# Loading LoRA's shifted weights between quarters of x, and making most products between the turnings of x

### Which function is being tuned?

```python
def reference(x, cond, ...):                       # x: (32, 64, 1024) f32
    c = grouped_conv1d(x, weight, taps=9, groups=4) + cond @ c_weight.T + bias
    lin = lambda x, wq, A, B: x @ tile(wq, (1, 4)).T + (x @ A.T @ B.T) * 0.5
    x = x + lin(silu(lin(c, w1q, a1, b1)) * lin(c, w3q, a3, b3), w2q, a2, b2)   # hidden 2752
    y = mixture_of_8_weights(cond)(x)              # per sample 64x64, MLP and softmax of cond
    x = x + topk_router(y)                         # 64 experts, 8 kept, expert biases mixed
    return x
```

### What was edited?

The load of ashT is issued after the second quarter of x instead of after pairs. Tiles 0 to 3 of the products are issued after the second turning of x, tiles 4 and 5 after the third; one tile is left between the convolution and its turning, and one behind it. For that, a tile waits only for the copies of its own quarter. The products' sums move to PSUM bank 2 and the context's to bank 3. The warm matmuls ahead of everything are 44 instead of 64, go to bank 2, and alternate between two places in it.

```diff
-WARM = 64
+WARM = 44
...
             for q in range(FOLD):
                 sp.dma_start(x8[:, q], x8_d[:, q]).then_inc(in_x[q], 16)
+                if q == 1:
+                    sp.dma_start(ashT[:], ash_d).then_inc(in_ash, 16)
             sp.dma_start(pairs[:], pairs_d).then_inc(in_pairs, 16)
-            sp.dma_start(ashT[:], ash_d).then_inc(in_ash, 16)
...
-            act.activation(yst[:], ps[:, 6, 0:TOK], ACT.Copy).then_inc(yst_ok, 1)
+            act.activation(yst[:], ps[:, 2, 0:TOK], ACT.Copy).then_inc(yst_ok, 1)
...
-                for _ in range(n):
-                    pe.matmul(ps[:, bank, 0:P], warm[:], warm[:], start=True, stop=True)
+                for at in range(n):
+                    pe.matmul(ps[:, bank, at % 2 * P:(at % 2 + 1) * P], warm[:], warm[:], start=True, stop=True)
...
                 pe.wait_ge(in_ash, 16)
-                pe.wait_ge(xT_ok, FOLD)
                 for t in tiles:
                     q, par = divmod(t, PHASE)
+                    pe.wait_ge(xT_ok, q + 1)
...
-            keep_warm(WARM, 0)
+            keep_warm(WARM, 2)
...
             for q in range(FOLD):
                 turn_x(q)
                 keep_warm(WARM_TURN[q], 0)
+                if q == 1:
+                    products(range(2 * PHASE))
+                if q == 2:
+                    products(range(2 * PHASE, 3 * PHASE))
             conv()
-            products(range(LT // 2))
+            products(range(LT - 2, LT - 1))
             turn_conv()
-            products(range(LT // 2, LT))
+            products(range(LT - 1, LT))
             pe.wait_ge(wL_half, 1)
             layer(0, 0, False)
```

More of the change, by code:

```diff
@@ L614, in _ @@
             for h in range(2):
-                dve.tensor_scalar(cb8[:, h], ps[:, 2, h * PAIRS:(h + 1) * PAIRS], B("cbias2")[:, h:h + 1], float(FOLD), ALU.add, ALU.mult)\
+                dve.tensor_scalar(cb8[:, h], ps[:, 3, h * PAIRS:(h + 1) * PAIRS], B("cbias2")[:, h:h + 1], float(FOLD), ALU.add, ALU.mult)\
                     .then_inc(cb_ok, 1)
@@ L759, in context @@
                     for h in range(2):
-                        ins = pe.matmul(ps[halves[k], 2, h * PAIRS:(h + 1) * PAIRS], cwT2[:, h, :],
+                        ins = pe.matmul(ps[halves[k], 3, h * PAIRS:(h + 1) * PAIRS], cwT2[:, h, :],
                                         B("condT")[:, k * PAIRS:(k + 1) * PAIRS], start=(h == 0), stop=True, skip_group_check=True)
@@ L787, in products @@
                 pe.wait_ge(in_ash, 16)
-                pe.wait_ge(xT_ok, FOLD)
                 for t in tiles:
                     q, par = divmod(t, PHASE)
+                    pe.wait_ge(xT_ok, q + 1)
                     to = slice(t % 2 * CH, t % 2 * CH + YC)
-                    ins = pe.matmul(ps[to, 6, 0:TOK].rearrange("p (n c) -> p n c", c=GCH), ashT[:, t, :],
+                    ins = pe.matmul(ps[to, 2, 0:TOK].rearrange("p (n c) -> p n c", c=GCH), ashT[:, t, :],
                                     xT[:, q].rearrange("p (n s c) -> p s n c", s=PHASE, c=GCH)[:, par], start=(t < 2), stop=(t >= LT - 2),
```

### What did one profiled run look like?

How to read it: one execution, slowest core, us unless ns; L and a number is a source line. 1 busy time by engine, 2 the same in 40 slices (tenths; PEclk the granted TensorE clock), 3 DMA queues, 4 the chain that set the end, 5 groups by cost and what they waited for, 6 DMA issues and landing times.

```text
span 91.5 us, 1845 instructions; the slowest of 8 cores (90.4 to 91.5 us)
## 1 busy us (share of the span) xinstructions
PE 84.2 (92%) x741; PEld 72.2 (79%) x741; DVE 59.3 (65%) x122; ACT 45.5 (50%) x88; POOL 12.0 (13%) x22
## 2 busy tenths in 40 slices
PE   5999799999989999999999999999999999999320
PEld 5999555989889899899998966776586999996200
DVE  0023524759998999999979989793458104524970
ACT  4102654666899977979975679100000515324400
POOL 7200000004000000000000000098880000000000
PEclk9999999999999999999999999999999999999975
DMA  2999999999999999999940000000000000003044
GB/s 41 282 179 261 308 257 164 305 392 393 297 285 349 360 315 328 344 362 326 335 181 16 0 0 0 0 0 7 0 0 0 0 0 0 0 0 120 2 181 163
DMA packets 5584, 14.99 MB, mean 164 GB/s; under 512 B 788, under 2 KB 1688, under 8 KB 5576
## 3 DMA queue, kind: packets, MB, share of 16 engines
q1 hardware_dynamic: 5432, 14.73, 51.2%
q10 hardware_dynamic: 144, 0.15, 0.5%
HBM read 13.83 MB, written 1.05 MB: 163 GB/s over the span
## 4 chain that ended last, share of the span: by engine, by line
issue 39%; PE 16%; SPq 13%; DMA 13%; POOL 9%; DVE 3%; ACT 1%; DVEq 1%; POOLq 0%; ACTq 0%
DMA pc<-packC 13%; SPq L278 4%; PE ps L913 4%; POOL mixed L338 3%; POOL mixed L340 3%; PE ps L934 2%; SPq L293 2%; SPq L288 2%; POOL mixed L342 2%; SPq L284 2%; PE ps L892 1%; POOL agg L345 1%; PE ps L893 1%; PE ps L894 1%; PE ps L921 1%
## 5 line engine op out<-in xcount | busy, mean ns | idle before, releaser
L837 PE MATMUL ps<-xsH,wL 128*128 128x256 f32 x88 | 23.4, 290 | 0.2 <-DVE wL L524 0.2
L838 PE MATMUL ps<-xsH,wH 128*128 128x256 f32 x88 | 22.4, 278 | 0.0
L837 PEld LDWEIGHTS ps<-xsH,wL 128*128 128x128 f32 x88 | 16.6, 188 | 1.4 <-DVE wL L524 0.5
L843 PE MATMUL ps<-xsL,wH 128*128 128x256 f32 x88 | 17.3, 279 | 0.0
L838 PEld LDWEIGHTS ps<-xsH,wH 128*128 128x128 f32 x88 | 16.5, 188 | 0.0
L843 PEld LDWEIGHTS ps<-xsL,wH 128*128 128x128 f32 x88 | 13.4, 188 | 0.0
L524 DVE TENSOR_TENSOR wL<-wraw,wH 128x1024 fp32r<-128x1024 f32 x9 | 11.0, 1219 | 0.8 <-ACT wH L391 0.8
L391 ACT ACTIVATE wH<-wraw 128x1024 fp32r<-128x1024 f32 x10 | 10.5, 1053 | 0.0
L429 ACT ACTIVATE flT<-ps 128x512 f32<-128x512 f32 (+1 forms) x5 | 2.5, 509 | 15.9 <-PE ps L913 15.9
L404 ACT ACTIVATE hr<-ps 128x256 f32<-128x256 f32 x22 | 8.0, 380 | 4.9 <-PE ps L843 4.6
L892 PE MATMUL ps<-w2H,hsH 128*128 128x512 f32 (+1 forms) x25 | 9.5, 378 | 0.0
(11 more groups left out here) (149 smaller groups left out, 133.7 us busy)
## 6 DMA issues: line engine op xcount, KB each, us to landing
wraw<-w SPq DMA_DIRECT2D x10, 512.0 KB, 11.6
w2raw<-w SPq DMA_DIRECT2D x7, 512.0 KB, 18.1
x<-x SPq DMA_DIRECT2D x4, 264.0 KB, 5.7
xn<-xn SPq DMA_DIRECT2D x2, 512.0 KB, 19.0
out<-fl SPq DMA_DIRECT2D x3, 256.0 KB, 2.5
pc<-packC SPq DMA_DIRECT2D x1, 596.0 KB, 11.8
wraw<-w SPq DMA_DIRECT2D x2, 256.0 KB, 8.2
ebn<-eb SPq DMA_DIRECT2D x1, 512.0 KB, 19.2
```

Of the source, the lines that this page charges most:

```text
L837: pe.matmul(to, lo, xsH[:, f], start=(f == 0 and m == 0 and not last), stop=False, skip_group_check=True)
L838: pe.matmul(to, hi, xsH[:, f], start=False, stop=False, skip_group_check=True)
L843: ins = pe.matmul(to, wH[:, i % WRING, at:at + P], xsL[:, f], start=False, stop=(last and f == FT - 1), skip_group_check=True)
```

### How fast was the old version?

| what | value |
|---|---|
| time, median of 2 runs | 93.42 us (93.31 to 93.52) |
| the profiled execution's own time, and its span | 93.31 us, 91.5 us |
| spans of the 8 cores | 90.4 to 91.5 us |
| busy: PE, DVE, ACT, POOL | 92%, 65%, 50%, 13% |
| granted clock over the span, cores | 0.970 to 0.990 |
| x quarters: 4 loads | 264.0 KB each, 5.7 us from issue to landing |
| pairs: 1 load | 160.0 KB, 8.0 us |
| ashT: 1 load | 144.0 KB, 7.9 us |

### Did it help?

Slower: a run takes 1.9% more time than it did.

| | before | after |
|---|---|---|
| time, all executions of the comparison | 93.8 us median (93.15 to 95.69, 10) | 95.75 us median (94.46 to 97.22, 11) |
| ratio | | 1.0186, interval 1.013 to 1.0243 |
| last fold of x starts, mean of 8 cores | 9.55 us | 10.66 us |
| convolution starts, mean of 8 cores | 10.48 us | 12.24 us |
| span of the slowest core in the profile | 91.5 us | 94.4 us |

The kernel is slower by 1.9%. The ratio is that of the mean times of the executions within 1.5% of the fastest of the same kernel (95.33 and 93.59 us); the profiled one of the changed kernel, 96.36 us, lies above that and does not enter it, so it shows more of what follows than most.

The account below looks back on a forecast made before the run. TensorE was taken to bound the kernel from the first layer onwards, so its stream's start counts. Convolution 0.36 us later, turning 0.3 us sooner: about +0.1 us, giving 93.5 us, range 92.7 to 94.9.

Parts of the forecast that it names:

- How much the early load delays pairs and x: Before the convolution: ashT's 144 KB ahead of pairs move their arrival from about 10.6 to 11.0, convolution 0.36 us later.
- That the last fold would be ready before pairs: Before the convolution: the last fold also waits for x but should be ready before pairs land at about 11.0.
- That the products fill gaps between the turnings: TensorE before the convolution: products fill some later gaps between turnings, so the pace should be up by the convolution.
- The turning of the convolution 0.3 us sooner behind it: Behind the convolution: three of four product tiles leave the path, so its turning starts some 0.3 us sooner.
- That the layer's third step waits for xsL: Layer's third step: it needs xsL from the turned output, so three tiles removed behind the turning gain nothing more.
- The prediction's alternative: Convolution: pace not doubled at its start, its 2.39 us grow by up to as much; about 95.7 us; slower-by-over-2% chance 0.15.

### Why was the prediction wrong?

The forecast was 93.5 us, a range of 92.7 to 94.9, and 81% for no change beyond 2%; measured were 95.75 us and a ratio of 1.0186. The main cause is that the stretch in which TensorE has no gaps begins later on every core, because the load of ashT, put ahead of two quarters of x, makes the last of x late, and with it the last fold, VectorE's adding of the last quarter. The convolution, which opens that stretch, started at 12.24 instead of 10.48 us (mean of the eight cores), where the prediction had 0.36 us; on the five cores whose clock did not fall it was 11.80, 1.3 us later, 0.37 of it came back behind the convolution, and xsL, for which the layer's third step waits, came 0.95 us later. The whole loss of the spans stands ahead of that point: from the start of xsL to the end a core took 75.5 to 76.2 us before and 75.4 to 75.9 after. On the other three cores the clock fell as well, xsL came 3.2 us later, and they set the time of that execution.

**How much the early load delays pairs and x: mis-sized.** The prediction took the 0.36 us between the arrivals of pairs and ashT on one core. In the mean of the eight cores these were 0.54 us apart (10.21 and 10.75 us), and in the changed kernel pairs arrived at 11.16, 0.95 us later, and the last fold of x began 1.1 us later. With the load moved alone, the last fold was 0.7 and 0.8 us later than with 44 warm matmuls alone on the same chip, the median core 0.9 us longer, and the kernel took 95.62 us, a ratio of 1.0206 (1.0144 to 1.0268, three executions): this one line is enough for a loss as large as that of the whole change. The bytes of ashT alone would be about 0.6 us, an estimate from 144 KB at 257 GB/s, the mean rate from 2.3 to 11.4 us before. SyncE also issues what stands behind ashT later, pairs at 3.07 instead of 2.58 us, as each issue occupies it for about 0.43 us or more; whether that adds to the delay no run shows. The Trainium skill, page "DMA: Bandwidth & Descriptors", section "Queues, rings and completion order", says that on each DMA engine descriptors are consumed in ring order; the trace agrees, as everything behind ashT moved and the second quarter of x, ahead of it, did not (the first fold began at 5.9 to 6.9 us, before at 6.1 to 7.1).

**That the last fold would be ready before pairs: wrong, and already in the kernel before.** The prediction read one core, the slowest, and it was the only one of eight whose convolution waited long for pairs (0.58 us). On the other seven the convolution began 0.85 to 0.88 us after the last fold's start, so it was x that set it (on one of them pairs came at the same time). With ashT's load alone moved it followed the fold by 0.85 to 0.95 us on all eight cores: x again, and x was what the load delayed.

**That the products fill gaps between the turnings: half seen.** They do, but TensorE works in program order, and the products of the third quarter wait 0.78 us for ScalarE's copy, with the last turning behind them. The prediction did not name this wait. In the changed kernel the convolution began 1.58 us after the last fold in the mean; with these products put behind the convolution it was 0.9 us, but the turning of the convolution then lost its 0.37 us again and the kernel was no faster (96.14 us, the median core 0.9 us over the kernel before, as in the change itself), so the wait's net price of some 0.3 us is not seen in a time. With the 64 warm matmuls restored and the products left between the turnings, TensorE never waited for x on the core shown, began the convolution 2.2 us after the last fold in the mean, and took 1.0174 (1.0139 to 1.0209) of the time before: there the order of the instructions is what delays the convolution.

**The turning of the convolution 0.3 us sooner behind it: right.** It came 0.55 us after the convolution's end instead of 0.92, a gain of 0.37. That the layer's third step waits for xsL was right as well: the trace after has that wait, 0.20 us.

**The clock: looked for in the wrong place.** The prediction's alternative was that with 44 warm matmuls the pace would not have doubled by the convolution, and it gave about 95.7 us for it (93.5 and the full 2.39 us would be 95.9). The measured time is near that by luck: in the profiled execution the pace had doubled on all eight cores before the 44 warm matmuls ended, as they took 3.9 to 4.8 us, and 4.87 us where the pace stayed slow throughout (one core of the changed kernel with 12 more warm matmuls in each of two gaps between the turnings). What three of the eight show is that the granted clock fell again, to 0.50 (1.2 GHz) for 3.4 us, after a stretch of waits. The convolution then took 3.3 to 3.5 us instead of 2.39, and these cores' spans were 93.4 to 94.4 us against 91.7 to 92.2. Such a fall also came with only ashT's load moved and all 64 warm matmuls (two of eight cores, twice), and with 44 warm matmuls alone (two of eight in one comparison, ratio 1.0049, and three of eight in the other, 1.0207). No profile has it in which the changed kernel ran with 64 warm matmuls or with its gaps filled. The Trainium skill, page "TensorE: Matmul & The Clock Gate", part 1, says that the default state is throttled and that activity releases the throttle; the trace agrees in the direction, with the clock at 0.50 after microseconds of 0.13 to 0.59 us of work.

**How the parts add up: they do not.** ashT's load alone costs 2.1%, the warm matmuls alone between nothing and 2.1% (the latter from two executions), load and order with 64 warm matmuls 1.7%, and all together 1.9 and 2.1% in two comparisons. The time is that of the slowest core, and it has three parts. Of the 1.7 us between the mean times behind the ratio 1.0186, about 0.95 is the median core's, the median of the eight spans (92.17 against 91.2 us), which is the later start. About 0.7 is that the longest core stands further above the median core: 1.3 us, where it was 0.55 in later executions of the kernel before on two chips. That is what single cores lose: of the twelve cores of all profiles that were more than 1.0 us over the median, ten had the clock at 0.50 ahead of 20 us. The last 0.1 us is time outside the spans. What the runs suggest, without proving it, is that one loss takes the place of the other: either TensorE waits for x, and then single cores lose about 1.2 us or more to the clock; or warm matmuls and products fill the time, and then the filler itself stands ahead of the last turning. Filling the two gaps of the changed kernel with 24 warm matmuls left no fall in its profile and the ratio at 1.0181 (1.0105 to 1.0258). In the repeat of the changed kernel (95.27 against 93.42 us) the median core was 1.2 us longer, which is the later start; the other 0.7 us lies mostly outside the spans and stays open, as the profiled execution of that repeat had no fall and took 95.25 us.

### What carries over to other kernels?

A load put ahead of the transfers that the critical path waits for delays them by its bytes or more, here 0.7 to 1.1 us for 144 KB where the bytes alone would be about 0.6. Take that delay, and the question which transfer comes last, from all cores and not from one: the slowest core of the profile waited 0.6 us for the weights, and on none of the other seven did they come clearly after x. Work put into the gaps of an engine that runs in program order moves everything behind it to after its own wait, so ask of each piece what it waits for and which instruction stands behind it. Where the time is that of the slowest of eight cores, look at each core's arrivals and clock: here waits of about a microsecond went with a halved clock on three cores and with none on five. And a loss is easiest to place by one row per core: if the time from there to the end is the same in both kernels, everything lies ahead of it.

### What did the runs show of the hardware that was not expected?

- In six of the ten profiles of the changed kernel and of the variants some core fell to a granted clock of 0.50 at some point between 10.5 and 12.5 us, 13 cores in all, and each stayed there for 3.4 us. On core 2 of the changed kernel no single wait of TensorE's matmuls ahead of it was longer than 1.28 us.
- The profile's granted clock does not show the slow pace at the beginning: in the kernel before it is 1.00 on every core up to 20 us, while TensorE issued 12 matmuls between 4 and 5 us and 11 between 6.0 and 6.5. It was 1.00 too on a core of the changed kernel with its gaps filled, where twelve warm matmuls took 1.49 us instead of 0.83.
- The same load lands at different times on the eight cores of one execution: in the changed kernel the third quarter of x was there at 8.7 us on one core and at 10.4 on another.
- The time exceeded the longest span by 1.7 to 1.9 us in all executions with 64 warm matmuls and in those with the gaps filled, but by up to 2.7 us in about half of those with 44 and gaps (2.55 us in the profiled execution of the repeated changed kernel, 95.25 against 92.7 us). This was not explained.
